# Query features loaded in two parts, and the second head's powers issued earlier in the transfer queue

## The diff under test

`load_early` is new. It loads columns 0 to 767 of the first head's query features, for the next body, in three transfers at tile 4 of the body; `load_head` then loads the remaining 384 columns of the queries and all of the keys at tile 6. The second head of a body is still loaded whole, and `w_in` counts nine transfers instead of six for the first head. The two loads of the second head's powers, `load_pows(2 * j + 3, ...)`, go from behind the rows and the output store of tile 7 (and behind the rows of tile 8) to ahead of the rows of these tiles.

```diff
--- before.py
+++ after.py
@@ -512,6 +512,8 @@
 SLOTS = 3
 EVERY = UNITS // TILES
 CROSS = 2 * PF // GROUPS
+QUERIES = (PF - 1) // GROUPS
+PARTS = (9, 6)
 
 
 def runs_of(tile):
@@ -648,11 +650,24 @@
                                 sp.wait_ge(feat_stored[slot], 16 * (slot_sum(STORES_OF, slot, TILES) * m + slot_sum(STORES_OF, slot, CROSS + 1)))
                         if not (type(m) is int and m == 0):
                             sp.wait_ge(chain_filled, MULS * (STEP * (m - 1) + (STEP if par else FREE)))
-                        feat = S["feat"][bass.ds(2 * (m + par) - par, 1)].rearrange("o s a f p n -> (o s) a f (p n)")
-                        for side in range(2):
-                            for place, which in enumerate(((0, 1, 0), (0, 0, 1))[side]):
-                                sp.dma_start((wq, wk)[side][place * PF:(place + 1) * PF, par].rearrange("f p n -> f (p n)"),
-                                             feat[side, which]).then_inc(w_in[par], 16)
+                        feat = S["feat"][bass.ds(2 * (m + par) - par, 1)].rearrange("o s a f p n -> (o s) a f p n")
+                        late = slice(0 if par else UT * QC, N)
+                        for place, which in enumerate((0, 1, 0)):
+                            sp.dma_start(wq[place * PF:(place + 1) * PF, par, :, late], feat[0, which][:, :, late]).then_inc(w_in[par], 16)
+                        for place, which in enumerate((0, 0, 1)):
+                            sp.dma_start(wk[place * PF:(place + 1) * PF, par].rearrange("f p n -> f (p n)"),
+                                         feat[1, which].rearrange("f p n -> f (p n)")).then_inc(w_in[par], 16)
+
+                    def load_early(m):
+
+                        for slot in range(SLOTS):
+                            sp.wait_ge(feat_stored[slot], 16 * (slot_sum(STORES_OF, slot, TILES) * m + slot_sum(STORES_OF, slot, QUERIES + 1)))
+                        if not (type(m) is int and m == 0):
+                            sp.wait_ge(chain_filled, MULS * (STEP * (m - 1) + KT))
+                        feat = S["feat"][bass.ds(2 * m, 1)].rearrange("o s a f p n -> (o s) a f p n")
+                        for place, which in enumerate((0, 1, 0)):
+                            sp.dma_start(wq[place * PF:(place + 1) * PF, 0, :, 0:UT * QC],
+                                         feat[0, which][:, :, 0:UT * QC]).then_inc(w_in[0], 16)
 
                     def load_v(h, m, par):
 
@@ -679,6 +694,7 @@
                             store_feat(0, tile - 1)
                         load_uv(*((0, tile + 2) if tile + 2 < TILES else (1, tile + 2 - TILES)))
                         if tile == CROSS + 2:
+                            load_early(0)
                             load_head(0, 0, 0)
                     load_pows(1, 0)
 
@@ -688,6 +704,8 @@
                                 store_feat(j, TILES - 1)
                             else:
                                 store_feat(j + 1, tile - 1)
+                            if tile >= TILES - 2:
+                                load_pows(2 * j + 3, tile - TILES + 2)
                             load_uv(*((j + 1, tile + 2) if tile + 2 < TILES else (j + 2, tile + 2 - TILES)))
                             if tile == 0:
                                 load_head(2 * j + 1, j, 1)
@@ -700,15 +718,13 @@
                             if tile == 3:
                                 load_pows(2 * j + 2, 1)
                             if tile == 4:
+                                load_early(j + 1)
                                 out_group(j, 0)
                             if tile == 6:
                                 load_head(2 * j + 2, j + 1, 0)
                             if tile == 7:
                                 out_group(j, 1)
                                 load_v(2 * j + 2, j + 1, 0)
-                                load_pows(2 * j + 3, 0)
-                            if tile == 8:
-                                load_pows(2 * j + 3, 1)
 
                     load_pows(1, 1)
                     body(0, True)
@@ -722,7 +738,7 @@
                     out_group(last_body, 2)
                     for ring in range(2):
                         sp.wait_ge(out_stored[ring], 16 * UT * (ROUNDS[ring] * BH // 2))
-                        sp.wait_ge(w_in[ring], 16 * 6 * (BH // 2 + 1 - ring))
+                        sp.wait_ge(w_in[ring], 16 * PARTS[ring] * (BH // 2 + 1 - ring))
                         sp.wait_ge(v_in[ring], 16 * (BH // 2 + 1 - ring))
                     sp.wait_ge(pows_in[0], 48 * (BH + 2))
                     sp.wait_ge(pows_in[1], 48 * (BH + 2))
@@ -796,7 +812,7 @@
 
                     def features_ready(m, par):
 
-                        pe.wait_ge(w_in[par], 16 * 6 * (m + 1))
+                        pe.wait_ge(w_in[par], 16 * PARTS[par] * (m + 1))
 
                     def values_ready(m, par):
 
```

## The computation

```python
diff = q[:, :, :, None, :] - k[:, :, None, :, :]
near0 = jnp.abs(diff) < 1e-08
safe = jnp.where(near0, jnp.float32(1.0), diff)
s = jnp.where(near0, R, jnp.sin(R * safe) / safe)
score = jnp.prod(s, axis=-1)
a4 = score ** 4
attn = a4 / (jnp.sum(a4, axis=-1, keepdims=True) + EPS)
out = jnp.einsum('bhqk,bhkd->bhqd', attn, v)
```

## Where the time went without the edit

| | before |
|---|---|
| time, median of 3 runs | 7239.95 us (7224.39 to 7252.23) |
| profiled execution | 7247.34 us, span 7245.5 us |
| VectorE busy | 5787.0 us (80%) |
| TensorE busy | 5477.8 us (76%) |
| GpSimd busy | 4655.7 us (64%) |
| ScalarE busy | 4356.3 us (60%) |
| VectorE multiplies of the chain, L1002 | 2457.7 + 2462.0 us, 5184 of them |
| hardware transfers | 1133.75 MB, 53.6% of 16 engines |

### Its profile

The page is one execution under the profiler, slowest core; times in us unless marked ns, Lnnn a source line. Parts: engine busy times, 40 slices in busy tenths (PEclk is TensorE's granted clock), DMA queues, the critical chain, the costliest instruction groups (busy, mean ns, idle before and its releaser), DMA issues. The chain is left out here.

```text
span 7245.5 us, 98899 instructions
## 1 busy us (share of the span) xinstructions
PE 5477.8 (76%) x25869; PEld 2309.8 (32%) x25869; DVE 5787.0 (80%) x6423; ACT 4356.3 (60%) x5646; POOL 4655.7 (64%) x2209
## 2 busy tenths in 40 slices
PE   2110069888888888888888888888888888885787
PEld 1110023333333333333333333333333333332555
DVE  5443069999988989998999889999999999995444
ACT  4332057777666667676776666767766777773121
POOL 2222168878777877787777777877877888772000
PEclk6555589999999999999999999999999999996666
DMA  6889555555555555555555555555555555553100
GB/s 167 208 209 225 179 161 172 165 164 168 162 166 167 166 162 165 166 168 164 165 167 160 163 161 165 165 163 163 170 164 164 169 171 164 165 169 110 28 22 23
DMA packets 303806, 1140.45 MB, mean 157 GB/s; under 512 B 36941, under 2 KB 67892, under 8 KB 288756
## 3 DMA queue, kind: packets, MB, share of 16 engines
q1 hardware_dynamic: 303220, 1133.75, 53.6%
HBM read 797.41 MB, written 343.39 MB: 157 GB/s over the span
## 5 line engine op out<-in xcount | busy, mean ns | idle before, releaser
L766 PE MATMUL f_slots<-f_wq,f_wk 108*128 108x384 f16 x13828 | 3082.8, 333 | 576.2 <-DVE f_prod L1002 229.3
L1002 DVE SCALAR_TENSOR_TENSOR f_prod<-f_slots,f_prod 128x768 f32<-128x768 f32 x2592 | 2457.7, 948 | 277.0 <-PE f_slots L766 274.3
L1002 DVE SCALAR_TENSOR_TENSOR f_expo<-f_slots,f_expo 128x768 f32<-128x768 f32 x2592 | 2462.0, 950 | 199.4 <-PE f_slots L766 129.4
L1042 POOL TENSOR_TENSOR f_prod<-f_prod,f_expo 128x768 f32<-128x768 f32 x864 | 1843.8, 2134 | 567.5 <-DVE f_prod L1002 555.7
L766 PEld LDWEIGHTS f_slots<-f_wq,f_wk 108*128 108x128 f16 x13828 | 1048.2, 98 | 2773.0 <-DVE f_prod L1002 986.9
L1036 POOL TENSOR_TENSOR f_expo<-f_expo,f_last 128x768 f32<-128x768 f32 x865 | 1575.0, 1821 | 286.1 <-ACT f_last L898 275.1
L891 ACT ACTIVATE f_prod<-f_slots 128x768 f32<-128x768 f32 x865 | 699.2, 808 | 886.5 <-PE f_slots L766 886.4
L898 ACT ACTIVATE f_last<-f_slots 128x768 f32<-128x768 f32 x865 | 701.9, 811 | 679.5 <-PE f_slots L766 647.5
L757 PE MATMUL f_slots<-f_ex 98*128 98x384 f16 x5190 | 1003.0, 329 | 63.0 <-ACT f_prod L891 38.1
L1025 POOL TENSOR_TENSOR f_uu<-f_uu,f_vb 128x1152 f32<-128x1152 f32 x297 | 785.2, 2644 | 73.2 <-DMA f_vb<-s_ktrig 52.5
L905 ACT ACTIVATE f_pow<-f_prod,f_r 128x768 f32<-128x768 f32 x864 | 803.3, 930 | 24.9 <-POOL f_prod L1042 24.9
(11 more groups left out here) (131 smaller groups left out, 3050.9 us busy)
## 6 DMA issues: line engine op xcount, KB each, us to landing
f_wq<-s_feat SPq DMA_DIRECT2D x195, 648.0 KB
f_wk<-s_feat SPq DMA_DIRECT2D x195, 648.0 KB
s_feat<-f_part SPq DMA_DIRECT2D x396, 288.0 KB, 11.1
f_uu<-s_qtrig SPq DMA_DIRECT2D x301, 216.0 KB
f_vb<-s_qtrig SPq DMA_DIRECT2D x301, 216.0 KB
f_uu<-s_ktrig SPq DMA_DIRECT2D x297, 216.0 KB
f_vb<-s_ktrig SPq DMA_DIRECT2D x297, 216.0 KB
f_odd<-s_qpows SPq DMA_DIRECT2D x66, 576.0 KB
```

The costliest lines, as they stand in the source:

```text
L766: mm = nc.tensor.matmul(slots[:, slot, k, 0:QC], wk[:, par, pair, kt], wq[:, par, pair, q], start=True, stop=True)
L1002: nc.vector.scalar_tensor_tensor(limb, slots[:, CHAIN_SLOTS[c % 2], :, 0:QC], GNORM, limb, ALU.mult, ALU.mult).then_inc(chained, 1)
L1042: nc.gpsimd.tensor_tensor(prod[:, w % RING], prod[:, w % RING], expo[:, w % RING], ALU.mult).then_inc(completed, 1)
```

## Timing with the edit

About level: a run takes 0.32% more time than it did.

| | before | after |
|---|---|---|
| time, median (19 runs each) | 7239.95 us | 7262.19 us |
| range of the runs | 7220.46 to 7262.87 | 7243.87 to 7295.29 |
| ratio to before, 95% interval | | 1.0032 (1.002 to 1.0043) |
| span of the profiled execution | 7245.5 us | 7247.9 us |
| VectorE waiting for TensorE, 1100 to 6500 us | 272.9 + 126.6 = 399.5 us | 1.7 + 376.5 = 378.2 us |

A forecast was written before the change was run, and what follows sets the result against it. VectorE's six multiplies a unit were taken as the bound, except at body handovers; 31 x 7.7 = 240 us saved there, from 7240 to 7000 us, 8 times in 10 between 6950 and 7080.

The forecast's parts named there:

- of which I estimate that 7 to 8 go: VectorE's handover gaps, 8.8 us a body: 7 to 8 us would vanish, the rest belonging to other fills and loop turns.
- except where a body of 27 units hands over to the next: At handovers GpSimd waits for the second head's powers, 287.0 us, and VectorE behind it for TensorE, 272.9 us.
- a stretch that has room: Where the query load's smaller pieces go: they cost only transfer time there, and no work leaves VectorE.
- The rival that the prediction named: Rows held back, so GpSimd waits for them, some 3 us a body more, about 7330 us; slower given 0.03.
- the two causes it named: What would hold the rows back: the query load in short pieces, and the powers' wait for unit 20.

## Looking back

### Why the prediction was wrong

**What was forecast.** That VectorE loses 8.8 us a body where one body of the attention loop hands over to the next, because the second head's powers come late; that these powers, issued some 20 us sooner, would be there in time; and that 7.7 us a body would then be gained, 240 us in all, to 7000 us. Measured: 7262.19 us, 0.32% slower.

**The mechanism up to the powers was right.** GpSimd's wait for them went from 287.0 to 0.6 us. VectorE's idle time ahead of the multiply behind them went with it (272.9 to 1.7 us).

**The step that failed** is "of which I estimate that 7 to 8 go": the removed wait was taken as gained time. The first sentence, that the loop is bound by VectorE's multiplies "except where a body of 27 units hands over to the next", was wrong at the root. In the kernel before the loop is bound by its transfers, and the wait for powers was only the place where their delay came out. Take that place away and it comes out at the next deadline: TensorE's wait for the second head's features at unit 8 (counted from 0; the first unit that uses them) went from 13.7 to 247.4 us, and GpSimd's for feature rows from 5.7 to 91.6 us. VectorE's idle time for TensorE was 399.5 us before and 378.2 us after.

**The signs stood in the profile before.** The sync queue waited only 48.6 us for computed features in the 5150 us from 1100 us on, and 168.4 us for its own stores of them to land; most of the rest (4493 us) it was issuing, or held back in an issue. A 144 KB row load took 13.64 us to issue, where others took 0.7, and two small output stores took 11.12 us while the transfer engines were 0.37 to 0.63 busy. The windows of that place, kernel before (stretch, length, each engine's busy time, granted clock, mean share of the 16 transfer engines, GB/s):

```profile
3094.00:3100.00 6.00, 5.55 (x30) 2.60 (x30) 6.00 (x9) 3.98 (x6) 4.19 (x3) 1.00 0.63 181
3100.00:3106.00 6.00, 6.00 (x34) 2.69 (x30) 6.00 (x8) 4.51 (x7) 5.16 (x3) 1.00 0.37 140
```

and the store in the sync engine's timeline:

```profile
3094.34 11.12 SPq L669 DMA_DIRECT2D s_out<-f_sums  x2
```

The prediction called the place of the query load "a stretch that has room". The mean share over the loop is 0.55, but that isn't room where the queue is held back at such a share.

**The main cause.** The loop takes as long as its transfers take to drain through the few transfer engines that they use. More than half of them are loads of `f_uu` and `f_vb` rows, led by 6, 4 or 2 groups, that is, with so few entries in the outermost dimension of the access. In the kernel before, for 1241 us of 5100 exactly 6 packets are in flight, for 1078 us exactly 12 (nearly always with a feature load among them, which 36 rows lead), and for less than a tenth of a microsecond none. What shows it is one run: with the changed order kept and only one factor's rows put together in DRAM, so that up to 48 rows lead a load instead of up to 6 groups, the kernel took 6926.6 us (ratio to before 0.9575) at the same bytes, the wait for the second head's features vanished, and the mean share of the engines rose from 53.5% to 60.8%. Three runs that loaded 2.0 MB less a body took 6919.8 to 6927.5 us: half of the second head's load left out with the old order, the same with the new order, and with the new order the first head's queries left out, for which nothing had waited. So neither the order nor the size of the load that is waited for counts, only what the engines have to drain. All four end at nearly the same time, and the queue then waits 506 to 1338 us for computed features: there the transfers no longer set the pace.

An estimate of the busiest engine's work in a body, from packet times of the kernel before: 60 row loads with 8 packets of 228 ns for each engine used, 109 us; 12 feature loads with 3 packets of 1.18 us, 42 us; the powers, 22 us if the loads of the even powers use 8 engines and the others 16; the feature stores over 16 engines 15 us, the output stores on one engine 7 us. That is some 195 us, and a body takes 175 us (5607 us / 32), so the estimate is an eighth too high. For some 140 us of the 5100 more than 16 packets are in flight, so one of the 16 engines can have two of them, and their times can't simply be added. The estimate says that the busiest engine's work is about as long as a body, no more. It assumes that all transfers begin at the same engines; the packet records don't name the engines. Three feature loads less are 3 x 3 x 1.18 = 10.6 us of the same estimate. The measured 330 us / 31 bodies is 10.6 us too, but that is luck: the gain ended where computation became the bound.

The Trainium skill, page "DMA: Bandwidth & Descriptors", section "Why a DMA increments its semaphore by 16 and not by 1", states this rule: a transfer is spread over the largest number up to 16 that divides the slowest dimension on both sides, and on the queues used here over the lowest-numbered engines. The traces agree on the number: 6 and 12 packets in flight, and 981.7 packets of 4 bytes a body where the rule gives 982 (1353.0 and 1354 with one factor's rows put together), if each engine of a transfer leaves one. That transfers share the same engines, the 612 us bear out in which row loads and feature loads together had 12 packets in flight; that these are the lowest-numbered ones no run here shows.

**What the change added.** The query load in two parts alone gave a ratio of 1.0029, the powers' move alone 1.0018, both together 1.0032; the intervals overlap, so the parts can't be told apart. Where these two to three thousandths come from is open. More packets (303,806 to 358,455) and row loads that now stand behind the powers are candidates; none was isolated.

**The rival that the prediction named**, that the rows would be held back and cost 3 us a body, was right in size (5.7 to 91.6 us, some 3 us a body) but not in effect, since that wait only took its share of the same total. It gave 7330 us; the time stayed within 0.4% of before. Of the two causes it named, the powers' place is the one: moved alone it gave 81.8 us of wait for rows, the query load in pieces alone 5.6 us.

**What did not explain it.** Moving the output stores and value loads to ScalarE left the changed kernel at 7250.16 us (ratio 1.0013, 0.9995 to 1.0031) and brought the kernel before to 7176.58 us (0.9915, 0.9879 to 0.9951). The sync engine's time in issues stayed the same in both, so the price of issuing isn't the bound; why the old order gained 0.85% is open. The Trainium skill says in "DMA: Bandwidth & Descriptors", section "Issuing engines are not separate DMA queues", that issuing from another engine saves only the time of the issue. The changed kernel agrees; the kernel before gained, though its sync engine saved no issue time in sum. Cutting the feature loads' rows into 2304-byte packets, on as many engines as before, gave 7280.01 us, so the length of these packets isn't the bound either.

### What to carry to other kernels

Before a wait for a transfer is priced as gain, see whether the queue that issues it ever waits for the computation. If it doesn't, and issues of small transfers take many microseconds, as here, suspect that the transfers are the bound, whatever their mean share, and that a wait removed at one deadline returns at the next. Leaving a transfer out that nothing waits for tests it in one run. Then look at how many packets are in flight at a time and at what dimension leads each transfer's access, on both sides: lay rows out in DRAM so that a larger number leads (48 rows for 6 groups here), rather than reorder the queue.

### What the runs showed of the hardware

- With transfers led by 36 rows the packets in flight stood at 12 (1078 us of 5100), with row loads led by 6 groups at 6 (1241 us), and with both together at 12 again (612 us of the 1078). The mean share of the engines was 0.55 there, and the queue was held back by as much as 13.64 us in one issue.
- The packets of 4 bytes a body numbered 981.7, 1017.8, 1125.8 and 1353.0 in four kernels, against 982, 1018, 1126 and 1354 engines by the rule for the spread. A look at them tells over how many engines transfers run.
- Packets of 18432 bytes took 1181 ns (15.6 bytes a ns), of 4608 bytes 228 ns (20), of 2304 bytes 106 ns (22), in the kernel before. Cut into 2304 bytes the same feature rows brought the mean of all 2304-byte packets to 135 ns, and nothing was gained.
- With the second factor's rows spread wider, 4608-byte packets took 271 ns in the mean instead of 222: part of the wider spread is paid back in slower packets, and the loop gained all the same.
- A stop at unit 8 costs clock as well. Windows of the kernel after (columns as in the windows above):

```profile
3124.00:3130.00 6.00, 6.00 (x22) 2.45 (x20) 3.65 (x5) 3.62 (x5) 2.85 (x2) 0.55 0.41 154
3130.00:3136.00 6.00, 5.55 (x30) 1.90 (x30) 5.81 (x7) 4.35 (x6) 4.31 (x3) 1.00 0.27 97
```

After TensorE had stood still for 5 us, the granted clock was 0.55 for 6 us, close to the lower of its two levels (1.2 of 2.4 GHz), and 1.00 again in the next 6 us; the first twelve pair products behind the stop took 4.20 us, where six a little earlier had taken 1.14 us.
